# Writing out the order of jobs of four engines in full, with finer jobs

## The edit

`PE_PROGRAM` lists TensorE's jobs one by one, and the bodies of the other three engines are lists of calls in place of the loop. Jobs are cut finer: the queries (`Q`) and a step of the cell (`SCAN`) are two jobs, `image_dots` comes in two halves, `reciprocal_std` leaves the two writes behind the reciprocal root to `keep_std`, `own_features` is in two parts, and row maxima, inverted sums and the copies of the transposed probabilities go one half at a time. The lists interleave the jobs in another order. The matmuls, the transfers and the elementwise operations stay the same in number and shape; a wait on `u_split` and one on the bank of `X` are new. The core of the diff:

```diff
+PE_PROGRAM = (
+    ("MAP", 0), ("MAP", 1), ("MAP", 2), ("Y", 0), ("Y", 1), ("Y", 2), ("WH", 0), ("Y", 3), ("Y", 4), ("WH", 1),
+    ("SUM", 0), ("WARM", 4), ("WH", 2), ("Z", 0), ("Z", 1), ("TX", 0), ("SUM", 1), ("WARM", 3), ("K", 0), ("MEAN", 0),
+    ("V", 0), ("TX", 1), ("Y", 5), ("Z", 2), ("Q", 0), ("K", 1), ("V", 1), ("S", 0), ("TX", 2), ("SUM", 2),
+    ("MEAN", 1), ("Y", 6), ("Z", 3), ("K", 2), ("Y", 7), ("V", 2), ("TX", 3), ("S", 1), ("Z", 4), ("T0", 0), ("Q", 1),
+    ("K", 3), ("Y", 8), ("MEAN", 2), ("T1", 0), ("V", 3), ("TX", 4), ("Z", 5), ("S", 2), ("T0", 1), ("SUM", 3),
+    ("T1", 1), ("K", 4), ("PV", 0), ("V", 4), ("TX", 5), ("S", 3), ("Y", 9), ("Q", 2), ("Z", 6), ("K", 5), ("V", 5),
+    ("T0", 2), ("MEAN", 3), ("S", 4), ("TX", 6), ("T1", 2), ("Y", 10), ("K", 6), ("T0", 3), ("SUM", 4), ("T1", 3),
+    ("Z", 7), ("Y", 11), ("PV", 1), ("T0", 4), ("S", 5), ("V", 6), ("WO", 0), ("TX", 7), ("MEAN", 4), ("Z", 8),
+    ("Q", 3), ("Y", 12), ("K", 7), ("V", 7), ("TX2", 0), ("T1", 4), ("TX", 8), ("SCAN", 0), ("S", 6), ("T0", 5),
+    ("Z", 9), ("SUM", 5), ("FI", 0), ("G", 0), ("T1", 5), ("S", 7), ("K", 8), ("PV", 2), ("V", 8), ("Y", 13),
+    ("TX", 9), ("X", 0), ("SCAN", 1), ("T0", 6), ("Z", 10), ("K", 9), ("Q", 4), ("V", 9), ("T0", 7), ("T1", 6),
+    ("TX", 10), ("S", 8), ("T1", 7), ("Z", 11), ("SCAN", 2), ("SUM", 6), ("PV", 3), ("K", 10), ("V", 10), ("S", 9),
+    ("TX", 11), ("Y", 14), ("WO", 1), ("T0", 8), ("SCAN", 3), ("K", 11), ("MEAN", 5), ("V", 11), ("MEAN", 6),
+    ("T1", 8), ("Q", 5), ("TX2", 1), ("Y", 15), ("T0", 9), ("Z", 12), ("S", 10), ("FI", 1), ("G", 1), ("TX", 12),
+    ("T1", 9), ("SCAN", 4), ("SUM", 7), ("Z", 13), ("PV", 4), ("K", 12), ("V", 12), ("S", 11), ("TX", 13), ("X", 1),
+    ("SCAN", 5), ("T0", 10), ("Z", 14), ("K", 13), ("Q", 6), ("T1", 10), ("V", 13), ("T0", 11), ("TX", 14), ("S", 12),
+    ("T1", 11), ("SCAN", 6), ("Z", 15), ("PV", 5), ("K", 14), ("WO", 2), ("V", 14), ("TX", 15), ("T0", 12), ("S", 13),
+    ("SCAN", 7), ("K", 15), ("Q", 7), ("T1", 12), ("TX2", 2), ("T0", 13), ("S", 14), ("T1", 13), ("FI", 2), ("G", 2),
+    ("SCAN", 8), ("PV", 6), ("S", 15), ("V", 15), ("T0", 14), ("WO", 3), ("SCAN", 9), ("MEAN", 7), ("T1", 14),
+    ("X", 2), ("PUT_X", 11), ("TX2", 3), ("T0", 15), ("T1", 15), ("G", 3), ("FI", 3), ("SCAN", 10), ("PV", 7),
+    ("X", 3), ("WO", 4), ("STATE", 11), ("PUT_X", 12), ("PUT_X", 13), ("TX2", 4), ("STATE", 12), ("FI", 4),
+    ("STATE", 13), ("G", 4), ("PUT_X", 14), ("STATE", 14), ("WARM", 2), ("PUT_X", 15), ("STATE", 15), ("X", 4),
+    ("CU", 0),
+)
...
 def pe_program():
 
-    jobs = [("MAP", 0), ("MAP", 1), ("MAP", 2), ("Y", 0), ("Y", 1), ("WH", 0), ("Y", 2), ("WH", 1), ("SUM", 0), ("Y", 3),
-            ("WH", WQ), ("WARM", WARM_BEFORE_MEAN), ("MEAN", 0), ("WARM", WARM_BEFORE_Z)]
-    jobs += [("Z", image) for image in range(FIRST_Z)]
-    for s in range(FIRST_STEP, LAST_STEP + 1):
-        to_add, to_gate = group_ending(BACK_GROUPS, s - 2), group_ending(BACK_GROUPS, s - 3)
-        if attends(s + 2) and s + 2 >= FIRST_Z:
-            jobs += [("Z", s + 2)]
-        if has_small(s, 0) and not has_small(s - 1, 1):
-            jobs += [("SMALL", (s, 0))]
-        if attends(s + 1):
-            jobs += [("K", s + 1)]
-        if to_add is not None:
-            jobs += [("WO", to_add)]
-        if attends(s + 1):
-            jobs += [("V", s + 1)]
-        if to_gate is not None:
-            jobs += [("TX2", to_gate)]
-        if s == EARLY_GATES_AT:
-            jobs += [("FI", to_gate), ("G", to_gate)]
-        if attends(s - 1):
-            jobs += turned(s - 1)
-        if has_small(s, 0) and has_small(s - 1, 1):
-
-            jobs += [("SMALL", (s, 0))]
-        if attends(s + 2):
-            jobs += [("TX", s + 2)]
-        if attends(s):
-            jobs += [("S", s)]
-        if has_small(s, 1):
-            jobs += [("SMALL", (s, 1))]
-        for image in TOK_AT.get(s, ()):
-            jobs += [("Y", image)]
-        if s == EARLY_GATES_AT:
-            jobs += [("X", to_gate)]
-        elif to_gate is not None:
-            jobs += [("FI", to_gate), ("G", to_gate), ("X", to_gate)]
-        if tok_group_at(s - 1) is not None:
-            jobs += [("SUM", tok_group_at(s - 1))]
-        if tok_group_at(s - 2) is not None:
-            jobs += [("MEAN", tok_group_at(s - 2))]
-        if pair_at(s) is not None:
-            jobs += [("PV", pair_at(s))]
-    jobs += [("WO", 3), ("SMALL", (15, 0)), ("S", 15)] + turned(14) + [("TX2", 3), ("SMALL", (15, 1))] + turned(15)
-    jobs += [("FI", 3), ("G", 3), ("PV", 7), ("X", 3), ("PUT_X", 11), ("STATE", 11), ("WO", 4), ("PUT_X", 12),
-             ("STATE", 12), ("TX2", 4), ("FI", 4), ("G", 4), ("PUT_X", 13), ("STATE", 13), ("PUT_X", 14), ("STATE", 14),
-             ("X", 4), ("PUT_X", 15), ("WARM", WARM_AFTER_LAST), ("STATE", 15)]
-    return jobs + [("CU", 0)]
+    return list(PE_PROGRAM)
...
+
+            def keep_std(n):
+
+                at = n % 2
                 pool.wait_ge(rstd_ready, n + 1)
-
                 pool.tensor_tensor(xs[:, at, :, D:D + 1], var[:, at].unsqueeze(2), rstd[:, at].unsqueeze(2), ALU.mult)\
                     .then_inc(std_ready, 1)
                 taken(pool, "MEAN", tok_group(n))
                 pool.tensor_copy(xs[:, at, :, D + 1:D + 2], means[:, n].unsqueeze(2)).then_inc(mean_ready, 1)
...
+                if levels == OUTER:
+                    back(band(LO3), band(HI3), own_lo2[rows, :])
+                    pool.wait_ge(own_step, done + 1)
+                    scaled_down(own_lo2[rows, :])
+                    pool.wait_ge(own_step, done + 2)
+                    back(own_lo2[rows, :], band(HI2), own_lo1[rows, :])
+                    pool.wait_ge(own_step, done + 3)
+                    scaled_down(own_lo1[rows, :])
+                    return
                 pool.wait_ge(own_step, done + 4)
...
+            haar(pool, "pool", 1)
+            haar(pool, "pool", 2)
+            haar(pool, "pool", 3)
+            haar(pool, "pool", 4)
+            haar(pool, "pool", 5)
+            reciprocal_std(0)
+            haar(pool, "pool", 6)
+            reciprocal_std(1)
+            keep_std(0)
+            reciprocal_std(2)
+            keep_std(1)
+            haar(pool, "pool", 7)
+            haar(pool, "pool", 8)
+            reciprocal_std(3)
+            keep_std(2)
...
             variances(0)
-            split_wh(WQ)
+            split_wh(2)
             variances(1)
             take_x(0)
+            take_xt_hi(0)
+            split_u_high(0)
+            tok_exps(1)
             take_x(1)
...
+            variances(3)
+            exps(0, 0)
+            take_k(2)
+            split_u_high(2)
+            take_x(3)
+            exps(0, 1)
+            normalise(0, 0)
+            take_y(7)
+            take_xt_hi(3)
+            take_v(2)
+            variances(4)
+            normalise(0, 1)
+            exps(1, 0)
+            exps(1, 1)
+            take_y(8)
+            take_x(4)
+            take_probs_t(0, 0)
+            take_k(3)
+            normalise(1, 0)
...
-                for col, (first, end), weights in todo:
+                for col, (first, end), weights in todo[half * DOTS // 2:(half + 1) * DOTS // 2]:
...
+            def take_scan(n):
+
+                dve.wait_ge(small_full, smalls_before("SCAN", n) + 1)
+                gate_inputs(n)
+                dve.memset(spare[:, :], 0.0).then_inc(small_taken, 1)
+
+            def take_queries(pair):
+
+                dve.wait_ge(small_full, smalls_before("Q", pair) + 1)
+                spread_q()
                 dve.memset(spare[:, :], 0.0).then_inc(small_taken, 1)
 
...
                 dve.wait_ge(u_high_done, w + 1)
+                if w >= 2:
+                    dve.wait_ge(u_split, w - 1)
...
-            for n in range(2):
-                image_dots(n)
+            image_dots(0, 0)
+            image_dots(0, 1)
+            split_wh(0)
+            image_dots(1, 0)
+            image_dots(1, 1)
             dve.wait_ge(small_in, 64)
             tok_sums(0)
-            split_wh(0)
             take_logits(0)
+            image_dots(2, 0)
             dve.wait_ge(const_in, 16)
             tok_weights(0)
+            image_dots(2, 1)
+            image_dots(3, 0)
+            image_dots(3, 1)
             split_wh(1)
-            image_dots(2)
+            tok_sums(1)
+            take_logits(1)
+            take_xt_lo(0)
+            tok_weights(1)
+            image_dots(4, 0)
+            image_dots(4, 1)
+            split_u_left(0)
+            take_xt_lo(1)
             take_means(0)
...
+            row_maxima(7, 0)
+            invert_sums(6, 0)
+            take_scan(0)
+            invert_sums(6, 1)
+            take_attention(2)
+            row_maxima(7, 1)
+            next_state(0)
+            invert_sums(7, 0)
+            image_dots(12, 1)
+            take_xt_lo(9)
+            take_scan(1)
+            image_dots(13, 0)
+            invert_sums(7, 1)
```

(433 more changed lines are left out.)

225 lines of the change are left out of this document (59 added, 166 removed).

## The computation

```python
# three Haar levels; every band is weighted by a softmax of all detail coefficients; then the inverse
for _ in range(3):
    cur, h, v, d = _dwt2(cur)
    details.append((h, v, d))
aw = sigmoid(cur.reshape(B, -1) @ Wa + ba)
rec = cur * aw[:, :, None]
for (h, v, d), (Wd, bd) in zip(reversed(details), det_params):
    w = softmax(stack([h, v, d], axis=1).reshape(B, -1) @ Wd + bd, axis=-1)
    rec = _idwt2(rec, h * w[:, 0, None, None], v * w[:, 1, None, None], d * w[:, 2, None, None])
h = rec
# causal attention, 16 heads of 16, over the 256 rows of each image
x = layernorm(h)
q, k, v = x @ Wq.T, x @ Wk.T, x @ Wv.T
h = h + softmax(causal(q @ k.T / 4)) @ v @ Wo.T
# a gated cell that goes over the 16 images one after the other
x = layernorm(h)
for xt in x:
    ft, it = sigmoid(xt @ wf.T + c @ uf.T + bf), sigmoid(xt @ wi.T + c @ ui.T + bi)
    c = ft * c + it * tanh(xt @ wc.T + c @ uc.T + bc)
h = h + tanh(x @ wo.T + c @ uo.T + bo)
```

## Where the time went without the edit

| what | value |
|---|---|
| time, median of 2 runs | 256.19 us |
| the profiled execution, its own time | 257.11 us |
| span of its slowest core (core 1) | 255.3 us |
| spans of the eight cores | 249.3 to 255.3 us |
| TensorE (PE) busy | 214.4 us, 84% |
| VectorE (DVE) busy | 172.9 us, 68% |
| ScalarE (ACT) busy | 149.0 us, 58% |
| GpSimd (POOL) busy | 118.0 us, 46% |
| mean granted TensorE clock of core 1 | 0.892 |

### Profiler output for the unedited kernel

One profiled execution on the slowest core, in us unless ns is written; L12 is line 12 of the kernel. 1 busy time (PEld: TensorE's weight loads), 2 busy tenths in 40 slices (PEclk: granted clock), 3 DMA queues, 4 the chain that ended last, 5 costly groups with the idle time before them and its releaser, 6 DMA issues.

```text
span 255.3 us, 7825 instructions; the slowest of 8 cores (249.3 to 255.3 us)
## 1 busy us (share of the span) xinstructions
PE 214.4 (84%) x2882; PEld 174.9 (68%) x2882; DVE 172.9 (68%) x901; ACT 149.0 (58%) x483; POOL 118.0 (46%) x263
## 2 busy tenths in 40 slices
PE   8494868988799995999999999999958982996970
PEld 8253647846567864588887888889848861996860
DVE  1779875698899899385889988566470258263244
ACT  0322445749599994796897787978846535101012
POOL 0498029185587799682647624329342005001002
PEclk9959596899999999599999999999985997798695
DMA  7999800000000000000000000000000000000002
GB/s 201 305 292 338 293 0 14 1 6 5 3 9 5 4 8 1 8 6 3 8 4 8 9 0 9 3 8 8 9 2 0 3 5 0 0 5 0 3 3 83
DMA packets 4389, 10.66 MB, mean 42 GB/s; under 512 B 1408, under 2 KB 2688, under 8 KB 4096
## 3 DMA queue, kind: packets, MB, share of 16 engines
q1 hardware_dynamic: 3488, 9.80, 11.7%
q10 hardware_dynamic: 864, 0.37, 0.8%
HBM read 9.12 MB, written 0.52 MB: 38 GB/s over the span
## 4 chain that ended last, share of the span: by engine, by line
PE 44%; DVE 27%; ACT 13%; POOL 7%; issue 5%; DMA 3%; DVEq 0%; POOLq 0%
PE stage L1169 18%; DVE dot_junk L827 8%; ACT probs L631 5%; PE stage L1185 4%; PE scores L1305 3%; PE scores L1330 3%; DMA map_raw<-maps_in_d 3%; DVE scores L955 3%; PE stage L1233 3%; PE stage L1339 2%; POOL rstd L470 2%; ACT xs L622 2%; PE stage L1241 2%; ACT square_junk L613 2%; POOL yh L457 1%
## 5 line engine op out<-in xcount | busy, mean ns | idle before, releaser
L827 DVE CUSTOM_DVE_ANT_1 dot_junk<-yh,wmap 128x128 f32<-128x128 f32 (+1 forms) x144 | 45.4, 380 | 2.9 <-ACT yh L570 2.9
L631 ACT ACTIVATE probs<-scores,neg_max 128x128 f32<-128x128 f32 x64 | 26.2, 422 | 22.4 <-DVE neg_max L955 22.1
L955 DVE CUSTOM_DVE_ANT_0 scores<-scores,const 128x128 f32<-128x128 f32 x64 | 20.9, 389 | 17.7 <-PE scores L1330 17.6
L457 POOL TENSOR_SCALAR yh<-yh,band_s 128x64 f32<-128x64 f32 (+2 forms) x48 | 32.5, 693 | 0.0
L468 POOL TENSOR_SCALAR var<-var 128x2 f32<-128x2 f32 x16 | 4.4, 274 | 60.0 <-ACT square_junk L613 59.9
L1169 PE MATMUL stage<-xt_hi,wh_hi 128*128 128x256 f32 x64 | 21.1, 330 | 6.0 <-DVE xt_lo L975 6.0
L639 ACT ACTIVATE probs<-probs,row_inv_sum 128x128 f32<-128x128 f32 (+1 forms) x60 | 22.7, 473 | 0.0
L1185 PE MATMUL stage<-y,const 128*128 128x512 f32 x32 | 21.2, 756 | 1.4 <-DVE y L412 1.4
L518 POOL TENSOR_TENSOR ln<-ln,neg_half 128x1 f32<-128x1 f32 x5 | 2.9, 582 | 39.6 <-DVE ln L993 39.6
L1169 PE MATMUL stage<-wh_hi,xt_hi 128*128 128x256 f32 x64 | 19.5, 305 | 0.0
L1169 PE MATMUL stage<-xt_lo,wh_hi 128*128 128x256 f32 x64 | 19.1, 298 | 0.0
(11 more groups left out here) (174 smaller groups left out, 704.4 us busy)
## 6 DMA issues: line engine op xcount, KB each, us to landing
xin<-x_in_d SPq DMA_DIRECT2D x8, 512.0 KB, 19.2
w_rest<-rest_in_d SPq DMA_DIRECT2D x1, 1280.0 KB, 18.4
w_ffn<-ffn_in_d SPq DMA_DIRECT2D x1, 1024.0 KB, 23.1
map_raw<-maps_in_d SPq DMA_DIRECT2D x1, 768.0 KB, 6.9
qkv_raw<-qkv_in_d SPq DMA_DIRECT2D x1, 768.0 KB, 12.1
const<-consts_in_d SPq DMA_DIRECT2D x1, 602.0 KB, 10.8
own<-xs SPq DMA_DIRECT2D x32, 16.1 KB, 1.8
out<-h SPq DMA_DIRECT2D x3, 128.0 KB, 1.7
```

The lines of the kernel that those rows point to most:

```text
L457: last = pool.tensor_scalar(yh[:, at, :, first:end], yh[:, at, :, first:end], band_s[:, n, b:b + 1], None, ALU.mult)
L631: act.activation(probs[:, n % 2, m, first:end], scores[:, m, first:end], ACT.Exp, scale=-1.0, bias=neg_max[:, j:j + 1], accum_out=row_sum[ ...
L827: dve.tensor_tensor_reduce(junk, yh[:, at, :, first:end], weights, 1.0, 0.0, ALU.mult, ALU.add, level_dots[:, n, 0:1] if col == 9 else dot ...
L955: last = dve.tensor_tensor_reduce(at, at, causal[:, first:end], 1.0, HIGHEST, ALU.add, ALU.min, neg_max[:, 2 * m + part:2 * m + part + 1])
```

## On the chip

The kernel now needs 9.2% less time.

The changed kernel takes 232.4 us (median of 11 runs, 231.62 to 233.56) against 256.8 us (median of 10) beside it: 24.4 us less. The ratio is 0.9076, with a 95% interval from 0.9041 to 0.9111. A few executions (265.68 us of the kernel before, 275.98 us in one experiment) ran in a slower state that comes and goes whatever the kernel, so the ratios, and the medians in the experiments, are of the fast executions alone.

What follows compares the result with a forecast made beforehand. The prediction took TensorE to bound the kernel where the change acts. Its terms summed as 256.2 - 4.0 - 3.0 - 2.0 + 3.0 = 250.2 us, about 250 us, with a range of 242 to 259 us.

Steps and rivals of the forecast that it cites:

- the sign of the clock: Clock at 0.82 to 0.84 in three stretches; denser TensorE may get no more; with jobs behind slower ones, 3.0 us charged.
- The idle time that an order could reach: TensorE idle from 20 to 60 and 180 to 215 us, 18.4 us within reach of a better order.
- The tail: From 215 us, a chain of five cell steps that the new order leaves nearly as it was.
- the low part of the transposed features: TensorE's named wait of 6.0 us; 4.0 us less, as the transpose of image 0 comes before other work.
- the second layernorm: Two TensorE waits, 6.1 us; 3.0 us less, as the layernorm's followers come after more filling jobs.
- the first logits: TensorE's wait of 4.0 us; nothing gained, as the dots of images 0 and 1 still precede it.
- The further 2.0 us in the early idle: Smaller waits in the 9.2 us of TensorE's early idle should give 2.0 us more.
- The rival: Full TensorE stretch: ready jobs held behind late ones, 0.6 us for each of 16 images, about 260 us; slower 17%.

## Afterwards

### Why the prediction was wrong

The forecast was 250 us with a range from 242 to 259 us; 232.4 us were measured. The direction was right, the gain was four times what was forecast (24.4 us against 6).

**The main cause.** The new order on the four engines takes away four stretches in which TensorE stood idle behind 90 us (3.1, 2.4, 4.3 and 1.7 us, 11.5 us in all), and with each of them a stretch of 3.4 to 10 us, beginning in it or just behind it, in which TensorE's granted clock was 0.5, 1.2 instead of 2.4 GHz. With the old order and dummy matmuls in just these four idle stretches the kernel took 248.96 instead of 256.8 us, with the clock full on its slowest core from about 46 us until TensorE had nothing left to do: the clock is about 7.8 us of the gain (5 to 10 us by the interval). The waits are the larger part. 11.5 + 7.8 = 19.3 of the 24.4 us. Shorter waits add 1.6 us net (TensorE's idle time fell by 13.1 us in all); the last 3.5 us were not taken apart. No kernel was run with the finer jobs in the old order, or with whole jobs in the new one, so what the finer cuts bring by themselves is not shown.

**The step that failed: the sign of the clock.** The prediction found the clock at 0.82 to 0.84 in three stretches (20 to 40, 40 to 60 and 180 to 200 us), reckoned that a denser TensorE might get no more, and charged 3.0 us for that and for jobs stuck behind slower ones. In the two early stretches that held: 0.83 in both after the change. From 180 to 200 us the clock rose from 0.83 to 1.00, as it did from 100 to 120 us, a stretch that the prediction did not name. Behind 90 us it was low because TensorE had just stood idle, so the order that took the idle stretches away gave about 7.8 us back where a loss was charged. One job moved in the new order, which made a wait of 4.0 us, cost 7.7 us, and 4.8 us once the wait was filled with dummy matmuls. So an idle stretch of this kernel behind 90 us has to be priced at its own length and 2 to 3 us of clock more (2.9 us for this one, 7.8 / 4 = 2.0 us for each of the four). The Trainium skill, in "TensorE: Matmul & The Clock Gate", section "Terms", puts the penalty at about the throttled time times (1 - K/N), where K/N is the share of the clock that the throttle lets through; at half clock it is half of that time. In the trace before, the slowest core was throttled for 27.3 us between 100 and 242 us; by that rule this is an estimate of 13.6 us, and 7.8 us were measured with the idle filled. The runs agree in direction and are below in size. TensorE was busy for 22.7 of the 27.3 us, and the idle rest would have been idle at any clock; that explains 2.3 of the 5.8 us between the two, and the others stay open.

**The stretch around 100 us was left out.** The idle time that an order could reach was put at 18.4 us, from 20 to 60 and from 180 to 215 us. The wait of 3.1 us at 98 us and the low clock from 101 to 108 us were not in it. With the new order for the jobs up to about 179 us alone, the kernel gained 5.1 us, though its first 65 us were no faster.

**The tail was called nearly unchanged.** The five cell steps are the same, but from the first of them to the last product took 22.2 us before and 17.3 us after: a wait of 1.7 us for the layernorm of the last group became 0.4 us, and the low clock behind it went. With the new order for the jobs behind 179 us alone, the kernel took 239.3 us, 17.5 us of the gain.

**The single waits.** For the low part of the transposed features 4.0 us were forecast and 4.9 us gone (6.0 to 1.1); for the second layernorm 3.0 us and 4.7 us gone (6.1 to 1.4); for the first logits nothing was forecast, and the 4.0 us became 4.4 us of another wait in the same place, in the end for the transfer of an image. As sizes these steps held, the second a little small. Their places were misread: the waits were taken as lying between 20 and 60 and between 180 and 215 us, but the 6.0 and 6.1 us are totals over the whole span, and 1.5 us of the first stood at 67 us and 1.7 us of the second at 230 us, in the tail that was called nearly unchanged. The further 2.0 us in the early idle did not come: the stretches from 20 to 60 us have the same busy time and clock as before.

**The rival** of 260 us, a ready job held behind a late one in the full middle of TensorE, did not happen: from 120 to 200 us TensorE is busy for 20.00 us of every 20 after the change. That there is nothing to gain where TensorE is full at full clock held too.

### What to carry to other kernels

Look at the granted clock together with the idle time just before it falls: where each fall follows a wait, the wait costs more than its length (here 2 to 3 us more), and dummy matmuls in it tell the two parts apart in one run. In a kernel whose engines run fixed lists, look behind each wait of the busiest engine for what the releasing engine did last; here it was work that was not yet needed (nearly 7 us of GpSimd ahead of a reciprocal root of 0.84 us) or itself a wait for a later job (row maxima ahead of a layernorm). Cutting jobs finer and putting each where its input arrives was together worth 9% with not one operation less.

### What the runs showed of the hardware

Behind 45 us the clock fell in or just behind every idle stretch of TensorE of 1.7 us or more in the eight cores of the kernel before (four on each), and behind none of the stretches of 1.5 us or less that were seen there in the middle of the span (1.5 us at 61 to 67 us before, 1.3 us at 63 to 71 us and 1.0 us at 100 to 109 us after). It then stayed at 0.5 for 3.4, 6.8 or 10.2 us, although TensorE was busy again. Close to the end, ahead of the last product, an idle stretch of only 1.2 us was followed by a fall while TensorE still worked, on two cores of the kernel before and on one of the kernel with the dummy matmuls, so 1.5 us is no safe bound. With the dummy matmuls in the idle stretches of the old order two of the eight cores still had one low stretch of 3.4 us, near 225 us, without an idle stretch over 0.9 us ahead of it; what made that one fall is open.
